# State products by column halves in decay attention, and a later output projection in shifted attention

**Profiler page.** One profiled execution on the slowest core, in us unless ns is written; L12 is line 12 of the kernel. 1 busy time (PEld: TensorE's weight loads), 2 busy tenths in 40 slices (PEclk: granted clock), 3 DMA queues, 4 the chain that ended last, 5 costly groups with the idle time before them and its releaser, 6 DMA issues. The chain is left out here.

```text
span 1905.4 us, 37537 instructions
## 1 busy us (share of the span) xinstructions
PE 1723.1 (90%) x12732; PEld 1472.1 (77%) x12732; DVE 1108.2 (58%) x2787; ACT 725.4 (38%) x1622; POOL 748.3 (39%) x690
## 2 busy tenths in 40 slices
PE   4899999999999999568688999999999999997497
PEld 1699999999999999524567888888888888886386
DVE  5355555555555555644645666666556666666676
ACT  3333343333333333232333433333333433333454
POOL 2355555555555555522651222222222222223555
PEclk8799999999999999779889999999999999999699
DMA  6000000000000000020001111111111111110001
GB/s 209 16 19 18 18 18 18 18 25 26 18 18 18 20 18 4 1 89 1 16 4 38 44 41 47 43 40 40 40 42 44 40 40 40 40 29 18 1 12 34
DMA packets 41829, 60.20 MB, mean 32 GB/s; under 512 B 6024, under 2 KB 32428, under 8 KB 41520
## 3 DMA queue, kind: packets, MB, share of 16 engines
q1 hardware_dynamic: 41776, 59.54, 10.9%
HBM read 40.64 MB, written 2.10 MB: 22 GB/s over the span
## 5 line engine op out<-in xcount | busy, mean ns | idle before, releaser
L1694 POOL TENSOR_TENSOR c_v<-c_v_raw,c_wv_and_bv 128x512 f32<-128x512 f32 x64 | 81.3, 1270 | 530.7 <-ACT c_v_raw L1527 530.7
L102 PE MATMUL a_ps<-a_w_hi,hTh 128*128 128x256 f32 x512 | 151.6, 296 | 8.0 <-POOL a_w_lo L721 8.0
L1544 ACT ACTIVATE c_probs<-c_masked_scores,c_minus_max 128x256 f32<-128x256 f32 x256 | 127.2, 498 | 59.2 <-DVE c_minus_max L1644 59.2
L104 PE MATMUL a_ps<-a_w_hi,hTl 128*128 128x256 f32 x512 | 144.8, 283 | 0.0
L103 PE MATMUL a_ps<-a_w_lo,hTh 128*128 128x256 f32 x512 | 144.5, 282 | 0.0
L1555 ACT COPY c_probsT<-c_ps 128x512 f32<-128x512 f32 x64 | 37.5, 587 | 274.6 <-PE c_ps L1457 274.5
L649 DVE TENSOR_TENSOR a_k<-a_ps,a_sig_kv 128x512 f32<-128x512 f32 x64 | 44.3, 692 | 154.4 <-ACT a_sig_kv L603 154.4
L1634 DVE TENSOR_TENSOR c_attnT_lo<-c_ps,c_attnT_hi 128x512 fp32r<-128x512 f32 x64 | 44.3, 692 | 152.9 <-ACT c_attnT_hi L1560 152.9
L738 POOL TENSOR_TENSOR a_y_lo<-hTf,a_y_hi 128x512 fp32r<-128x512 f32 x64 | 83.2, 1300 | 122.0 <-ACT a_y_hi L633 122.0
L1424 PEld LDWEIGHTS c_ps<-c_wv_and_bv,hTf 128*128 128x128 f32 x1024 | 125.7, 194 | 5.6
L1475 PE MATMUL c_ps<-c_probsT,c_v 128*128 128x128 f32 x512 | 109.8, 296 | 21.3 <-ACT c_probsT L1555 21.2
(11 more groups left out here) (286 smaller groups left out, 5232.5 us busy)
## 6 DMA issues: line engine op xcount, KB each, us to landing
w_landing<-in_w SPq DMA_DIRECT2D x16, 512.0 KB, 3.1
c_v_from_half<-c_v SPq DMA_DIRECT2D x64, 128.0 KB, 2.2
w_landing<-in_w SPq DMA_DIRECT2D x16, 384.0 KB, 3.0
c_v_from_half<-c_v SPq DMA_DIRECT2D x64, 96.0 KB, 2.2
wqk_and_biases<-in_wqk SPq DMA_DIRECT2D x2, 2056.0 KB, 10.1
BR<-in_wmod SPq DMA_DIRECT2D x2, 1536.0 KB, 9.7
ternary_landing<-in_w_ffn SPq DMA_DIRECT2D x16, 192.0 KB, 2.4
wo_landing<-in_wo SPq DMA_DIRECT2D x16, 128.5 KB, 2.1
```

Source lines behind the costliest of these rows:

```text
L102: pe.matmul(out, lh, rh, start=start, stop=False)
L104: return pe.matmul(out, ll, rh, start=False, stop=stop)
L1544: act.activation(pr[:, t, :], Sm[:, t, :], ACT.Exp, bias=nmx[:, t:t + 1], scale=-1.0, accum_out=den[:, b % 2, t:t + 1]).then_inc(s_exp, 1)
L1694: pool.tensor_tensor(v[:, b % 2], v0[:], bcast(wvb[:, D:D + P], 1, T), ALU.add).then_inc(s_v, 1)
```

**Old kernel.**

- median of three runs: 1909.56 us (1907.83 to 1909.94)
- profiled execution, its own time: 1907.44 us
- its span: 1905.4 us
- TensorE matmuls busy: 1723.1 us, 90% of the span
- TensorE weight loads busy: 1472.1 us, 77%
- VectorE busy: 1108.2 us, 58%
- ScalarE busy: 725.4 us, 38%
- GpSimd busy: 748.3 us, 39%
- value products L1475 idle before, for ScalarE's copy L1555: 21.2 us

**Reference program.**

```python
aw = jnp.einsum('bhid,bhjd->bhij', qi, ki) * dd
intra = jnp.einsum('bhij,bhjd->bhid', aw, vi)
inter = jnp.einsum('bhid,bhde->bhie', qi * qd_, state)
new_state = state * bd_ + jnp.einsum('bhsd,bhse->bhde', ki * kd_, vi)
...
return gate * attn @ out_w.T
```

```python
scores = jnp.einsum('cblhd,bslhd->blhsc', q_all, k_sh) * scale
mixed = jnp.einsum('blhsc,c->blhs', scores, w_mix[0])
attn = jax.nn.softmax(mixed, axis=-1)
out = jnp.einsum('blhs,bslhd->blhd', attn, v_sh).reshape(B, L, H * D)
return out @ wo.T + bo
```

**Patch.** In decay attention each state product of 128x128 is made as two products of 64x64, which write partitions 0 to 63 and 64 to 127 of the PSUM bank, and they are issued first in the step, ahead of the scores. VectorE copies the blocks into a state tile whose other blocks are zeroed once at the start, in place of the masked multiplication. In shifted attention TensorE makes the output projection of the unit before after the transposes and ahead of the value products; it was made ahead of the projections of the next unit. VectorE's sum of that output and ScalarE's copy of the output weights move back accordingly.

```diff
         def state_products(b, u):
+            reach(pe, s_kT, u + 1)
             reach(pe, s_ks, u + 1)
             reach(pe, s_v, u + 1)
             for c in range(T - 1):
-                mm = pe.matmul(ps[:, bst, c * P:(c + 1) * P], ks[:, b % 2, c, :], v[:, b % 2, c, :],
-                               start=True, stop=True)
+                for d in (slice(0, D0), slice(D0, P)):
+                    mm = pe.matmul(ps[d, bst, c * D0:(c + 1) * D0], ks[:, b % 2, c, d], v[:, b % 2, c, d],
+                                   start=True, stop=True)
             mm.then_inc(s_kvst, 1)
...
+            state_products(b, u)
             scores(u)
             if not last:
                 project_kv(hn, bn, u + 1)
-            state_products(b, u)
-            if not last:
                 project_q(hn, bn, u + 1)
...
             reach(dve, s_kvst, u + 1)
-            dve.tensor_tensor(st[:], ps[:, bst, 0:3 * P].rearrange("p (c n) -> p c n", c=3),
-                              bcast(cn[:, CB:CB + P], 1, 3), ALU.mult).then_inc(s_kvm, 1)
+            for d in (slice(0, D0), slice(D0, P)):
+                ins = dve.tensor_copy(st[d, :, d], ps[d, bst, 0:3 * D0].rearrange("p (c n) -> p c n", c=3))
+            ins.then_inc(s_kvm, 1)
...
+        dve.memset(st[:], 0.0).then_inc(s_zst, 1)
         dve.wait_ge(s_zacc, 1)
+        dve.wait_ge(s_zst, 1)
...
@@ shifted attention, TensorE @@
-            if not (isinstance(u, int) and u == 0):
-                project_out(h if b else h - 1, u - 1)
             if not last:
                 project(hn, bn, u + 1, bpq, 0, s_pq, s_q)
                 project(hn, bn, u + 1, bpk, 1, s_pk, s_k)
                 project_v(hn, bn, u + 1)
             transpose_probs(u)
+            if not (isinstance(u, int) and u == 0):
+                project_out(h if b else h - 1, u - 1)
...
             attend(b, u)
...
@@ ScalarE @@
-            if b == 0:
-
-                reach(act, s_ol, 16 * h)
-                reach(act, s_outp, 8 * h)
-                act.copy(woh[:], oland[:]).then_inc(s_woh, 1)
...
             if not (is_last(h, N) and b == B - 1):
                 v_raw(u + 1)
+            if b == 0:
+
+                reach(act, s_ol, 16 * h)
+                reach(act, s_outp, 8 * h)
+                act.copy(woh[:], oland[:]).then_inc(s_woh, 1)
...
@@ VectorE @@
-            if not (isinstance(u, int) and u == 0):
-                sum_out((b - 1) % B, u - 1)
...
             dve.tensor_copy(pT[:, T:2 * T, :].rearrange("p j n -> p (j n)"), ps[:, bs + 1, :]).then_inc(s_pTd, 1)
+            if not (isinstance(u, int) and u == 0):
+                sum_out((b - 1) % B, u - 1)
```

More of the change, by code:

```diff
@@ L439, in decay_attention @@
     bq, bkv, bg, bst, bsc, bat = 0, 1, 3, 4, 5, 7
-    (s_wl, s_ml, s_ol, s_w, s_whi, s_dec, s_wo, s_zacc, s_zsq, s_pkv, s_pq, s_pg, s_kt, s_kvst, s_sc, s_attn, s_outp, s_sigkv,
+    (s_wl, s_ml, s_ol, s_w, s_whi, s_dec, s_wo, s_zst, s_zacc, s_zsq, s_pkv, s_pq, s_pg, s_kt, s_kvst, s_sc, s_attn, s_outp, s_sigkv,
      s_sigq, s_sigg, s_kT, s_sq, s_mask, s_k, s_v, s_kvm, s_st, s_q, s_acc, s_y, s_yh, s_yl, s_wos, s_woh, s_ks,
@@ L443, in decay_attention @@
         nc, ctx, *["a_" + n for n in (
-            "w_landed masks_landed wo_landed w_staged w_hi_done decays_staged wo_staged acc_zeroed sq_zeroed kv_projected q_projected "
+            "w_landed masks_landed wo_landed w_staged w_hi_done decays_staged wo_staged states_zeroed acc_zeroed sq_zeroed kv_projected q_projected "
             "g_projected k_transposed kv_products scores attn out_projected sig_kv_done sig_q_done gate_done kT_done "
```

**Outcome.** Run time went down by 2.7%.

The kernel takes 1857.11 us (median of 4 runs, 1856.32 to 1859.3), against 1909.43 us of before (4 runs): 52.3 us less, a ratio of 0.9729 with a 95% interval of 0.9712 to 0.9746. The prediction was 1870 us with a range of 1853 to 1888.

What follows compares the result with a forecast made beforehand. TensorE was taken to bound both changed stages. From 1909.6 us, 16 (halved state products) and 29 (filled hole) came off and 7 (head-change stalls) went back: 1871.6, stated as 1870 us, range 1853 to 1888.

Steps and rivals of the forecast that it cites:

- TensorE bounds both stages: Both changed stages: TensorE sets the time; in the decay stage busy for all of every 100 us at granted clock 1.00.
- Filling the hole saves 0.45 us per unit, 29 us: Shifted stage: the moved output projection fills about 0.5 us of empty issue before the value products, in each of 64 units.
- one more switch between exact (fp32) and rounded (fp32r) operands: Shifted stage: the moved output projection adds one operand switch, 0.1 us taken off each unit's saving.
- A stall at each head change gives back 7 us: Shifted stage: next head's query projection waits for GpSimd's low part of its weights, 0.4 us, with restart 0.5, 15 times.
- Halving the state products saves 0.25 us per unit, 16 us: Decay stage: twelve half-width, half-length passes replace six and take about 0.33 us instead of 0.59, in 64 units.
- The evidence for sharing: Half-width score passes of 256 columns take 0.12 us each, full transposes of 128 columns 0.13 us, so half-width passes share the array.
- The way to slower: Decay halves do not overlap at 64 columns, +38 us; moved projection yields only 20 us: 1928 us; chance of slower 0.03.

**Why the prediction was right, and where its steps were off.**

**The main cause.** The output projection of the shifted stage fills a hole in TensorE's work. Before, TensorE transposed the probabilities, and then stood until ScalarE had copied them out of PSUM. The value products, which read that copy, began 1.37 us after the first transpose, of which the eight transposes need 0.87 us at their pace of 0.11 us; the first of them then lost another 0.18 us by a slow start. With twelve independent passes (1.5 us) between the two, the value products follow at once, and an ordinary unit of that stage takes 10.73 us, from 11.41. Putting the output projection back in TensorE's old order, ahead of the projections of the next unit, while the other engines kept the new one gave 1892.3 us instead of 1857.1. Putting it just ahead of the transposes, late but not in the hole, gave 1898.8 us, and made that stage 41.7 us longer than in the kernel after. Measured from the first to the last matmul of the scores, the shifted stage became 34.4 us shorter, with the stall that it got at head changes already taken off, and the decay stage 18.8 us; the whole kernel gained 52.3 us.

**TensorE bounds both stages: right.** It was and is busy for 100 of 100 us in the decay stage, and for 594.68 of 600 us in the shifted one, from 582.75. The granted clock stayed at 1.00, which is the upper of its two levels, 2.4 GHz.

**Filling the hole saves 0.45 us per unit, 29 us: the mechanism right, the size too small, and this is the step that missed.** Its worth was 41.7 us, 0.67 us in each of 62 periods. The empty time of 0.5 us was read rightly: 1.37 less 0.87 us. Two terms beside it were off. The prediction put nothing for the slow start of the value products, 0.18 us, though the trace of before had it: 0.07 us after the first group, which waits for ScalarE's copy, and 0.10 us after the third, the first to read VectorE's copy, which ended 0.06 us before it. No run separates these two parts. And it took something off for one more switch between exact (fp32) and rounded (fp32r) operands. It said 0.1 us, but 0.5 less 0.1 is 0.4 and not the 0.45 us that it then used, so its sum holds 0.05 us. No such tax was measured. The first rounded pass starts 0.79 us after the first transpose, 0.08 us sooner than eight exact passes at their pace would let it, and its second comes 0.20 us later where the others are 0.12 us apart, so the two cancel. An ordinary unit with the projection moved late, but not into the hole, has the switch too and took 11.41 us, as before. The query projection did start 0.1 us slower behind the scores, but the output projection had paid the same there before. So 0.50 and 0.18 us make the 0.68 us by which the ordinary unit became shorter.

**A stall at each head change gives back 7 us: right.** The query projection now reaches the next head's weights before GpSimd has their low part. With the projection late but outside the hole the stage took 7.3 us more than before, of which the 15 units with the stall hold 6.6 us, 0.44 us each. The trace after shows TensorE's matmuls waiting 5.7 us in 15 waits for it.

**Halving the state products saves 0.25 us per unit, 16 us: about right in size, incomplete in cause.** The stage gained 18.8 us, 0.30 us per unit. Half-width passes do run side by side at 64 columns: twelve of them and the change to the scores take 0.45 us. From the last value products to the scores are 0.56 us with them in between and 0.21 us without, so they cost 0.35 us, near the 0.33 us predicted; the full-width products in the old place had cost 0.67 us and not the 0.59 us of the prediction, as the first query pass behind them took 0.31 us where the others take 0.23. The evidence for sharing was read a little too favourably: start to start a transpose takes 0.11 us and not 0.13, but a half-width pass of twice the columns takes 0.12 us, so the conclusion stands. What the prediction lacks is the place. It put the gain down to the halves alone, and the halves and the place only work together, so that its size came out right is in part luck. The products at full width in the old place made the stage 701.7 us long; by halves in the old place 702.6 us; at full width at the front 714.6 us; by halves at the front 682.9 us. Entering and leaving a group that tiles the array otherwise than its neighbours costs about 0.1 us each way and more. At the front, directly behind value products that are split by the same 64 columns, the halves come without a further change; in the old place, between full-width projections, they pay two, 0.31 us a unit together (702.6 against 682.9 us for 63 periods), and that eats all they save.

The page "TensorEngine Tiling (Array Packing)" of the Trainium skill, under Key Properties, says that "Changing tiling mode (not just tile) drains the TensorE". The traces agree in kind: a full-width group enters 0.21 us after half-width value products, where a half-width one enters after 0.11 us, and a half-width group enters 0.21 us after full-width projections, where a full-width one enters after 0.12 us. That the drain is what takes this time is the page's account; the runs show only where the time is lost.

**The way to slower did not come.** It had half passes that do not overlap, 1.2 us for twelve. They took 0.45 us with the change to the scores.

**The sum.** Predicted were 16 + 29 - 7 = 38 us; measured over the two stages were 18.8 + 41.7 - 7.3 = 53.2 us. Of the 15 us between them 13 are the hole and 3 the decay stage. The measured time of the kernel lies 13 us under the forecast of 1870 us.

**What to carry to other kernels.**

When an engine that sets the pace must wait for another to copy its result, look for work of its own that is independent and as long as the copy, and put it there; here a place one step earlier lost 7 us. Measure the hole from the pace of the passes around it, from start to start, and count the slow start behind it as part of it. Split small products over the array only where a neighbouring group is split the same way, and judge the split and the place together: here the split alone gave nothing, the place alone lost 13 us, and both together gave 19.

**What the runs showed of the hardware that was not expected.**

A change between full-width and half-width use of the array costs as much as several short passes. With full-width exact products set between half-width value products and row-split scores, each unit took 0.20 us more than with the same products between full-width projections (714.6 against 701.7 us for 63 periods). The passes on both sides of them at the front are exact as they are, so it is the tiling and not the kind of operand that changes there.

The switch between exact and rounded operands at full width, for which 0.1 us was expected, cost almost nothing: six full-width exact passes between rounded projections took 0.67 us, where six at their pace of 0.11 us make 0.66. The first rounded pass starts early behind them and its second late by as much, so a reader who looks at one of the two distances alone finds a gain or a cost that is not there.

Matmuls behind a wait lose more than the wait: the value products waited 0.33 us by the trace, while 0.50 us of issue were empty and 0.18 us went into a slow start. Filling the hole made an ordinary unit 0.68 us shorter.
